# Centring moved to VectorE, and a reordered hand-over into attention

## What was changed

In the head, tiles 4 to 7 are centred by DVE instead of POOL; ACT takes the first two relus before it rounds the second half of the weights, and PE's first two tiles go half by half of the weights; two adjacency casts stand elsewhere in ACT's order. At the turn into attention, DVE makes the last transposed copy of layer two (`hi2_last`) and the last two copies of hh (`hh_copy`) instead of ACT; ACT makes the first half of row 2's leaky sum before the late halves of rows 0 and 1; row 0's exponent is one instruction; the first n column is scaled before the last dot product; PE has three more keep-warm matmuls. The masks stay where they were.

```diff
 O_BANKS = 2
 ROW_BUFFERS = 4
 COUNTED = 2
+EARLY_ROWS = 3
+DVE_COPIED = 2
 DIRECT = 2
 ROWS_IN = (6, 7, 0, 1, 2, 3, 4, 5)
 ACT_MASKS = {4: 0, 5: 1}
 LOOP_MASKS = {4: 2, 5: 3, 6: 4}
 LATE_MASKS = {2: 5, 3: 6, 4: 7}
 X_LOADS = [(0, 1), (2, 3), (4, 5, 6, 7)]
-POOL_CENTERS = (4, 5, 6, 7)
 PAIRS = 4
 T1_GROUPS = [(0,), (1,), (2,), (3,), (4, 5), (6, 7)]
 STORES = [(0, 1), (2, 3), (4, 5), (6,), (7,)]
...
     halves = [slice(0, N // 2), slice(N // 2, N)]
     COUNTED_FROM = T - COUNTED
     DIRECT_FROM = T - DIRECT
+    DVE_FROM = T - DVE_COPIED
     EARLY = T // 2
 
     widths = [len(X_LOADS[0]) * D] + K * [2 * D] + [len(X_LOADS[1]) * D, len(X_LOADS[2]) * D, SMALL, P]
...
                     pool.sem_inc(pool_passed)
                 pool.tensor_tensor(mi_b[:, t, :], mi_b[:, t, :], b_bc, ALU.add).then_inc(mi_b_ready, 1)
 
-            def center1(t):
-                pool.wait_ge(moments_ready[0], t + 1)
-                pool.sem_inc(pool_passed)
-                pool.tensor_scalar(xn[:, t, :], xs[:, t, :], moments[:, 0, t, 0:1], None,
-                                   ALU.subtract).then_inc(xn1_pool, 1)
-
             for n in range(PAIRS):
-                for t in POOL_CENTERS[2 * n - 4:2 * n - 2] if n >= 2 else ():
-                    center1(t)
                 norm1_scale(n)
             for t in range(T):
                 add_bias(t)
...
 
             def add_hh(t):
 
-                pool.wait_ge(hh_ready, t + 1)
+                if t < DVE_FROM:
+                    pool.wait_ge(hh_ready, t + 1)
+                else:
+                    pool.wait_ge(hh_dve, t - DVE_FROM + 1)
                 pool.tensor_tensor(xs[:, t, H:D], xs[:, t, H:D], hh[:, t, 0:H], ALU.add).then_inc(res_ready, 1)
 
 
...
 
             weight_round(0)
             hi1(0)
+            hi1(1)
             weight_round(1)
-            hi1(1)
             hi1(2)
             linear_copy(0)
             hi1(3)
             linear_copy(1)
             hi1(4)
             linear_copy(2)
-            linear_copy(3)
+            adj_columns(0)
             hi1(5)
-            adj_columns(0)
-            linear_copy(4)
+            for t in range(3, T):
+                linear_copy(t)
             adj_columns(1)
-            for t in range(5, T):
-                linear_copy(t)
 
             def hi2(t):
                 act.wait_ge(t_done[1], t + 1)
...
 
             def leaky(t, cols=slice(0, N)):
 
-                act.wait_ge(n_spread, EARLY if cols.stop == N // 2 else T)
-                act.wait_ge(hh_ready, t + 1)
+                act.wait_ge(n_spread, EARLY if cols.stop < N else T)
+                if t < DVE_FROM:
+                    act.wait_ge(hh_ready, t + 1)
+                else:
+                    act.wait_ge(hh_dve, t - DVE_FROM + 1)
                 if t < COUNTED:
                     act.wait_ge(deg_ready, t + 1)
                 if t >= ROW_BUFFERS:
...
                     make_mask(ACT_MASKS[t])
             hi2(T - 2)
             hh_copy(T - 3)
-            hh_copy(T - 2)
-            hi2(T - 1)
+            leaky(2, halves[0])
             leaky(0, halves[1])
             leaky(1, halves[1])
 
             def exponent(t):
                 scores = row[t % ROW_BUFFERS]
                 act.wait_ge(scores_ready, t + 1)
-                if t == 0:
-                    for h, cols in enumerate(halves):
-                        act.activation(scores[:, cols], scores[:, cols], ACT.Exp, bias=neg_max[:, 0:1], scale=-1.0,
-                                       accum_out=den_half[:, h:h + 1]).then_inc(p_ready, 1)
-                    return
                 act.activation(scores, scores, ACT.Exp, bias=neg_max[:, t:t + 1], scale=-1.0,
                                accum_out=den[:, t:t + 1]).then_inc(p_ready, 1)
 
...
                 exponent(t)
                 if t - 1 in ACT_HALVES:
                     copy_pT_half(t - 1)
-                if t == 0:
-                    hh_copy(T - 1)
                 if t < T - 2:
-                    leaky(t + 2)
+                    leaky(t + 2, slice(N // 2 if t + 2 < EARLY_ROWS else 0, N))
             copy_pT_half(T - 1)
 
         @block.vector
...
             center1(1)
             weight_rest(0)
             lo1(0)
+            lo1(1)
             weight_rest(1)
-            lo1(1)
             dve.wait_ge(x_loaded[1], 16)
             stats1((2,))
             center1(2)
...
             lo1(2)
             dve.wait_ge(x_loaded[2], 16)
             stats1((4, 5))
+            center1(4)
+            center1(5)
+            lo1(3)
             mj_rest(0)
-            lo1(3)
             stats1((6, 7))
             mj_rest(1)
+            center1(6)
+            center1(7)
             lo1(4)
             mj_rest(2)
-            mj_rest(3)
             lo1(5)
-            for t in range(4, T):
+            for t in range(3, T):
                 mj_rest(t)
 
             def attention_sums(k):
...
                 add_neighbours(t)
                 stats2(t)
                 center2(t)
+                if t == T - 1:
+                    scale_n(t - 1)
                 dot_n(t)
-            for t in range(DIRECT_FROM, T):
-                scale_n(t)
+            scale_n(T - 1)
 
             def mask_ready(t):
                 if t in ACT_MASKS.values():
...
                 return dve.tensor_tensor_reduce(buffer, buffer, mask[t][:, cols], -1.0, start, ALU.add, ALU.min, lowest)
 
             def first_scores(half):
-                dve.wait_ge(leaky_ready, 2 * half + 1)
+                dve.wait_ge(leaky_ready, EARLY_ROWS * half + 1)
                 if half == 0:
                     mask_ready(0)
                     dve.sem_inc(dve_passed)
...
                     score_rows(0, halves[1], neg_max_part[:], neg_max[:, 0:1]).then_inc(scores_ready, 1)
 
             def scores(t):
-                dve.wait_ge(leaky_ready, t + 3)
+                dve.wait_ge(leaky_ready, t + 1 + EARLY_ROWS)
                 mask_ready(t)
                 dve.sem_inc(dve_passed)
                 score_rows(t, slice(0, N), FAR, neg_max[:, t:t + 1]).then_inc(scores_ready, 1)
...
 
             def result(t):
 
-                dve.wait_ge(p_ready, t + 2)
-                if t == 0:
-                    dve.tensor_tensor(den[:, 0:1], den_half[:, 0:1], den_half[:, 1:2], ALU.add).then_inc(den_ready, 1)
-                    dve.wait_ge(den_ready, 1)
+                dve.wait_ge(p_ready, t + 1)
                 dve.reciprocal(rden[:, t:t + 1], den[:, t:t + 1]).then_inc(rden_ready, 1)
                 dve.wait_ge(rden_ready, t + 1)
                 dve.wait_ge(att_done, t + 1)
...
                 dve.scalar_tensor_tensor(xs[:, t, 0:H], o_bank[t % O_BANKS][:, 0:H], rden[:, t:t + 1], xs[:, t, 0:H], ALU.mult,
                                          ALU.add).then_inc(out_ready, 1)
 
+            def hi2_last():
+
+                dve.wait_ge(t_done[1], T)
+                dve.tensor_copy(h2T[:, :, N - P:N], t_bank[(T - 1) % 2][:, 0:K * P]
+                                .rearrange("p (k c) -> p k c", k=K)).then_inc(h2_dve, 1)
+
+            def hh_copy(t):
+
+                dve.wait_ge(hh_done, t + 1)
+                dve.wait_ge(rstd_ready[1], t + 1)
+                dve.sem_inc(dve_passed)
+                dve.tensor_scalar(hh[:, t, :], hh_bank[t % 2][:, 0:HC], rstd[:, 1, t:t + 1], None,
+                                  ALU.mult).then_inc(hh_dve, 1)
+
             first_scores(0)
+            hi2_last()
             first_scores(1)
             scores(1)
+            for t in range(DVE_FROM, T):
+                hh_copy(t)
             copy_pT(0, slice(0, T // 2))
             copy_pT(0, slice(T // 2, T))
             scores(2)
...
                 if n >= 4:
                     pe.wait_ge(h_lo_ready, n - 3)
                 for q, t in enumerate(T1_GROUPS[n]):
-                    if t in POOL_CENTERS:
-                        pe.wait_ge(xn1_pool, POOL_CENTERS.index(t) + 1)
-                    else:
-                        pe.wait_ge(xn_ready[0], t + 1)
+                    pe.wait_ge(xn_ready[0], t + 1)
                     for k in range(K):
                         ins = nc.tensor.transpose(t1_result(n)[:, k, P * q:P * q + P], xn[:, t, P * k:P * k + P], ident[:])
                 ins.then_inc(t_done[0], 1)
 
-            def linear(tiles):
-
-                for t in tiles:
+            def linear_rounded(t, f):
+
+                nc.tensor.matmul(lin_bank[t % LIN_BANKS], hT_hi[:, f, P * t:P * t + P], wl_hi[:, f, :], start=f == 0, stop=False)
+
+            def linear_weight_rest(t, f):
+
+                nc.tensor.matmul(lin_bank[t % LIN_BANKS], hT_hi[:, f, P * t:P * t + P], wl_lo[:, f, :], start=False, stop=False)
+
+            def linear_rows_rest(t):
+
+                rows = slice(P * t, P * t + P)
+                pe.wait_ge(h_lo_ready, t + 1)
+                products(lin_bank[t % LIN_BANKS], [(hT_lo[:, f, rows], wl_hi[:, f, :]) for f in range(K)],
```

(88 more changed lines are left out.)

## What the kernel has to compute

```python
def _L0_gnn_ref(x, adj, W, b):            # x: 8 x 1024 x 256, adj: 1024 x 1024
    Wi, Wj = (W[:, :Din], W[:, Din:])
    mi = jnp.einsum('bkd,od->bko', x, Wi)
    mj = jnp.einsum('bkd,od->bko', x, Wj)
    a = adj.astype(x.dtype)
    deg = a.sum(axis=1)
    return deg[None, :, None] * (mi + b) + jnp.einsum('ij,bjo->bio', a, mj)

def _L1_gnn_ref(X, A, W, a):              # W: 256 x 128
    h = jnp.einsum('bnf,fo->bno', X, W)
    e = h @ a[0] + jnp.swapaxes(h @ a[1], 1, 2)
    e = jax.nn.leaky_relu(e, 0.2)
    e = e + NEG * (1.0 - A)[None, :, :]
    alpha = jax.nn.softmax(e, axis=-1)
    return jnp.concatenate([jnp.einsum('bij,bjo->bio', alpha, h), h], axis=-1)

h = jnp.maximum(_layernorm(x, axis=-1), 0.0)
x = x + _L0_gnn_ref(h, adj, L0_gnn_W, L0_gnn_b)
h = jnp.maximum(_layernorm(x, axis=-1), 0.0)
x = x + _L1_gnn_ref(h, adj, L1_gnn_W, L1_gnn_a)
```

## Baseline

| | |
|---|---|
| time, median of 3 runs | 74.64 us (74.58 to 75.91) |
| time of the profiled execution | 74.72 us |
| its span, slowest core | 72.8 us (cores 72.3 to 72.8) |
| granted TensorE clock | 1.0 on every core |
| busy PE / PEld / DVE / ACT / POOL | 66.2 / 56.2 / 51.1 / 48.5 / 29.9 us |
| chain that ended last, by engine | PE 66%, ACT 10%, DMA 6%, DVE 5%, issue 5%, POOL 4% |

### Profiler output for the unedited kernel

How to read it: one execution, slowest core, us unless ns; L and a number is a source line. 1 busy time by engine, 2 the same in 40 slices (tenths; PEclk the granted TensorE clock), 3 DMA queues, 4 the chain that set the end, 5 groups by cost and what they waited for, 6 DMA issues and landing times.

```text
span 72.8 us, 1414 instructions; the slowest of 8 cores (72.3 to 72.8 us)
## 1 busy us (share of the span) xinstructions
PE 66.2 (91%) x462; PEld 56.2 (77%) x462; DVE 51.1 (70%) x136; ACT 48.5 (67%) x89; POOL 29.9 (41%) x56
## 2 busy tenths in 40 slices
PE   3998799798999999999999999697999999999960
PEld 1334478475789999999999986266899999999950
DVE  1029898935325599999999686977889999994410
ACT  3404507475999942998994768799997998763000
POOL 1005205999998331544868630051450342240000
DMA  0599999999999999999400000000000120300331
GB/s 0 146 301 292 293 293 257 351 295 369 311 331 338 313 342 315 329 335 353 180 11 5 0 0 0 0 0 0 0 9 0 45 99 0 143 1 20 133 108 36
DMA packets 4183, 11.56 MB, mean 159 GB/s; under 512 B 464, under 2 KB 976, under 8 KB 4176
## 3 DMA queue, kind: packets, MB, share of 16 engines
q1 hardware_dynamic: 4032, 11.41, 48.2%
q10 hardware_dynamic: 144, 0.07, 0.4%
HBM read 10.42 MB, written 1.05 MB: 158 GB/s over the span
## 4 chain that ended last, share of the span: by engine, by line
PE 66%; ACT 10%; DMA 6%; DVE 5%; issue 5%; POOL 4%; DVEq 0%; POOLq 0%; ACTq 0%
PE single L830 17%; PE single L721 11%; PE single L722 10%; PE pair L655 10%; PE pair L650 6%; DMA xs<-in_front 6%; POOL xn L249 4%; ACT adj_t_raw L365 3%; ACT adj_t_raw L411 3%; DVE stats L436 2%; PE single L650 2%; PE single L700 2%; PE n_bc L751 2%; PE single L690 2%; PE pair L677 2%
## 5 line engine op out<-in xcount | busy, mean ns | idle before, releaser
L721 PE MATMUL single<-mj_hi,adjT 128*128 128x258 f32 (+1 forms) x64 | 16.2, 292 | 0.0
L830 PE MATMUL single<-hh,adj_t_raw 128*128 128x128 f32 x128 | 15.7, 276 | 0.1
L722 PE MATMUL single<-mj_lo,adjT 128*128 128x256 f32 x64 | 15.6, 281 | 0.0
L830 PEld LDWEIGHTS single<-hh,adj_t_raw 128*128 128x128 f32 x128 | 14.9, 192 | 0.3 <-DVE adj_t_raw L614 0.3
L721 PEld LDWEIGHTS single<-mj_hi,adjT 128*128 128x128 f32 x64 | 12.1, 189 | 0.2
L722 PEld LDWEIGHTS single<-mj_lo,adjT 128*128 128x128 f32 x64 | 12.1, 189 | 0.1
L365 ACT ACTIVATE adj_t_raw<-n_bc,hh 128x1024 f32<-128x1024 f32 (+1 forms) x10 | 9.2, 941 | 1.1 <-PE n_bc L751 1.1
L655 PE MATMUL pair<-ident,adj_t_raw 128*128 128x128 f32 x64 | 8.7, 276 | 1.3 <-ACT adj_t_raw L408 0.7
L265 POOL TENSOR_SCALAR mask_raw<-mask_raw 128x1024 f32<-128x1024 int32 x6 | 6.3, 1049 | 8.7 <-DVE neg_max L588 7.6
L228 POOL TENSOR_SCALAR rstd<-moments 128x1 f32<-128x1 f32 (+1 forms) x12 | 2.8, 234 | 16.7 <-DVE moments L440 16.3
L436 DVE BATCH_NORM_STATS2 stats<-xs 128x6 f32<-128x256 f32 x16 | 6.5, 422 | 4.2 <-DMA xs<-in_front 3.9
(11 more groups left out here) (76 smaller groups left out, 110.5 us busy)
## 6 DMA issues: line engine op xcount, KB each, us to landing
adj_t_raw<-in_adj_t SPq DMA_DIRECT2D x8, 512.0 KB, 13.3
mask_raw<-in_adj SPq DMA_DIRECT2D x8, 512.0 KB, 18.9
out<-xs SPq DMA_DIRECT2D x3, 256.0 KB, 2.3
xs<-in_front SPq DMA_DIRECT2D x2, 256.0 KB, 4.8
wl_raw<-in_front SPq DMA_DIRECT2D x2, 256.0 KB, 4.8
xs<-in_front SPq DMA_DIRECT2D x1, 512.0 KB, 6.7
small<-in_front SPq DMA_DIRECT2D x1, 384.0 KB, 7.5
out<-xs SPq DMA_DIRECT2D x1, 128.0 KB, 1.9
```

The source lines that it names most:

```text
L721: nc.tensor.matmul(bank[:, 0:width], w, mj_hi[:, j, 0:width], start=j == 0, stop=False)
L722: ins = nc.tensor.matmul(bank[:, 0:D], w, mj_lo[:, j, :], start=False, stop=j == T - 1)
L830: ins = nc.tensor.matmul(o_bank[t % O_BANKS][:, 0:H], pT[t % 2][:, j, :], hh[:, j, 0:H], start=j == 0, stop=j == T - 1)
```

## A guess before measuring

TensorE was taken as the bound where dense, waiting for normalised tiles in the head and at the turn into attention. 74.64 - 1.0 - 0.4 = 73.2 us, stated as 73.3 since VectorE is nearly full; range 72.7 to 74.2.

## Timing with the edit

New time over old: 0.9766, so faster.

The kernel took 72.92 us (median of 4 runs, 72.88 to 72.97) against 74.72 us before (4 runs), a ratio of 0.9766 with a 95% interval of 0.9747 to 0.9785: 1.80 us faster by the medians, 1.6 to 1.9 by the interval. One of the four runs before, at 75.91 us, counts as a slow one (over 1.5% above the fastest) and isn't in the ratio, which rests on 74.58, 74.64 and 74.79.

A forecast was written before the change was run, and what follows sets the result against it.

The forecast's parts named there:

- 1.0 in the head: Head: VectorE centring tiles 4 to 7 instead of GpSimd ends tile 7 near 16.1 us; products begin some 1.0 us sooner.
- 0.4 in the turn: Turn into attention: second exponent ends nearly 1.0 us sooner, row 2's scores stay, third exponent moves less; counted as 0.4 us.
- The step that failed: Head: first relu before second weight rounding starts matmuls 0.5 us sooner, but tile 2's centring stays at 10; adds about nothing.
- The way in which it was to get slower: VectorE's 1.3 us of centring delays linear-bank rests, late copies delay first transposed copies; ends at 75.0 us; slower: 0.04.

## Afterwards

### Why the prediction was nearly right, and where it was not

The prediction said 73.3 us, from 74.64 less 1.0 in the head and 0.4 in the turn; 72.92 us was measured. Its direction and both places were right, and it was 0.4 us short. The time lies in the stated range (72.7 to 74.2), near its fast end; the prediction held a gain within 2% for likelier (0.56) than the one of over 2% (0.40) that came.

**The main cause: GpSimd's centring of tiles 4 to 7 held up the last transposes of the head, and VectorE does it sooner.** This was foreseen. With this part alone the kernel went from 74.69 to 73.47 us, and with it alone undone the changed kernel went from 72.92 to 74.21. TensorE's transposes of these four tiles took it 1.87 us from start to start while GpSimd centred them and 0.70 with VectorE, in all eight kernels and on every core within 0.03 us. From the end of the last transposes to the first product it took 4.57 or 4.58 us in every kernel, so a GpSimd that is freer for its scale factors gives nothing there by itself. GpSimd took 0.92 us a tile, and VectorE 0.61 to 0.62 for a pair. GpSimd also had the scale factors and the bias in the same queue and was busy for 9.12 of the 9.50 us from 13.0 to 22.5; TensorE's last head transposes waited for it at 17.32 us and, in the changed kernel, for nobody at 15.62.

**The size of that term was short by 0.2 to 0.3 us.** The prediction put it at 1.0, and it measured 1.22 by itself and 1.29 where the others are in place. The prediction put the end of tile 7's centring at about 16.1 us and it was 15.38. Its figure is what comes of laying the listed durations of VectorE's instructions end to end. From the statistics of tile 4 to tile 7's centring those add up to 4.65 us (0.74 + 0.30 + 0.62 + 0.41 + 0.47 + 0.73 + 0.29 + 0.48 + 0.61), and the stretch took 4.01 (11.37 to 15.38), since each instruction starts some 0.08 us before the listed end of the one ahead. So VectorE had slack: TensorE took the tile up only at 15.62, behind its own matmuls.

**The step that failed: that the relus ahead of the second weight rounding add about nothing.** The prediction saw that VectorE's centring of tile 2 would stay at about 10 us, and took that for the gate. It wasn't: tile 2 was centred at 9.99 and transposed at 10.32, since TensorE was still at tile 0's matmuls. VectorE waits, in its order, for that tile's relu, before the statistics of tiles 4 and 5 that everything behind depends on. With the relu order alone TensorE took tile 2 up 0.06 us after its centring and not 0.33 (medians over the cores), those statistics came 0.21 us sooner behind it, and the kernel took 74.48 us against 74.73. With the centring on VectorE the head is bound by TensorE's queue, and taking the relu order out cost 0.40 us (73.32 against 72.92). This edit moves the second tile's relu ahead of the rounding, VectorE's rest of it and TensorE's first matmuls together; their shares weren't tried. My first theory after the result, that this order is worth something only together with the centring, fell with the run that had it alone.

**The turn was right in mechanism and size.** The prediction said that the second exponent would come nearly 1.0 us sooner, that row 2's scores would not, and that 0.4 would be left. Counted from the early spread of n (the neighbour term, spread over all partitions near the loop's end), the second exponent's start moved from 8.83 to 7.87 us behind it (0.96 sooner), the scores from 9.14 to 9.34, and the third exponent from 10.95 to 10.60. With the turn alone the kernel took 74.35 us against 74.73, 0.38 less, and from the spread of n to the last scaling every kernel with it took 30.16 us and every one without it 30.50 to 30.52. Which of the late copies and the whole first exponent costs the scores their 0.20 wasn't tried.

**The way in which it was to get slower did not come.** It said that VectorE's new work would hold up the rests that free the linear banks. VectorE was busy for 5.51 of 8.00 us there, and TensorE for all 8.00.

The parts add up within what the runs can tell (the interval of the centring alone is 0.80 to 1.56): centring 1.22, relu order 0.25, turn 0.38 make 1.85 beside the measured 1.80 us. ScalarE's cast order gains nothing that shows: with the old one the changed kernel took 73.05 us, in runs from 72.72 to 73.36, and the median core's loop, from the first product to the spread of n, took 17.60 us in place of 17.72. The prediction had put nothing down for the loop.

The Trainium skill, in "GPSIMD Engine Reference", section "Engine selection", says to use VectorE for elementwise work on a tile, and calls GpSimd about two times slower with two inputs but roughly at line rate with one. The choice of engine agrees with the traces. The second half does not for this operation: the centring has one tensor input and a scalar for each partition, and took 0.92 us on GpSimd against 0.35 on VectorE. The measurement decides.

### What to carry to other kernels

Before calling an earlier start lost in a wait, look for what the waiting engine's own queue would take up sooner: an operand that is ready does not mean that its consumer was standing there. On VectorE, take the distance between two starts in the trace, not the sum of the listed durations; here the sum was 0.64 us too long over 4 us. Once the helper engine's wait is gone, the next bound is the engine's own queue, and every earlier start then passes through.

### What the runs showed of the hardware that was not expected

GpSimd's time for one-input work with scalars did not follow the elements. The centring of 128x256 f32 with a scalar from memory for each partition took 922 to 932 ns, 3.6 ns for each element of a partition. Its mask of 128x1024, from int32 and with two constants, took 1049 ns, 1.0 ns for each. Whether the scalar from memory makes the difference wasn't tried.

An idle time in the profile can be too small for the wait behind it. TensorE showed 0.69 us of holes between 13.0 and 22.5 us, and the transposes that waited took it 1.17 us longer from start to start.

On VectorE two centrings in a row took 0.62 us together where one alone took 0.35, and a 0.41 us relu rest at 12.78 was followed by the next instruction at 13.11, 0.08 us ahead of its listed end. The Trainium skill, in "VectorE: DVE Perf Modes", section "The DRAIN you can't avoid", has it that the next operation starts only when the pipeline is empty, and adds that one that isn't held starts earlier. The trace agrees with the addition: in the sequence of the head each next instruction started 0.07 to 0.09 us before the listed end of the one ahead.
